# Pacing the mask loads, moving a data-dependent branch ahead of the expert loop, and letting the gather skip empty slots

### Which function is being tuned?

```python
x = x + _L0_attn_ref(_layernorm(x), Wq, Wk, Wv, Wo, bo)
x = x + _L0_ffn_ref(_layernorm(x), weight, scale, expert_masks, router_w)

# the feed-forward part
logits = jnp.einsum('bsd,ed->bse', x, router_w)
probs = jax.nn.softmax(logits, axis=-1)
top1_w, top1_idx = jnp.max(probs, axis=-1), jnp.argmax(probs, axis=-1)
w_q = jnp.clip(jnp.round(weight / THRESH), -1.0, 1.0)
w_scaled = w_q * scale[:, None]
for e_idx, mask_e in enumerate(expert_masks):          # 32 masks of 512 x 512 float32, 1 MB each
    y = jnp.einsum('bsi,oi->bso', x, w_scaled * mask_e)
    out = jnp.where((top1_idx == e_idx)[..., None], y * top1_w[..., None], out)
```

### What was edited?

Four things are changed together. (1) The range check of the gather now covers the 2048 token rows alone, so an empty slot moves nothing and its row buffer keeps what it held; the scratch loses its rows of zeros and the store that filled them. (2) A mask load waits for the later of its buffer coming free and a pace, `mask_due`: mask e for e > 13 waits until (e - 13) * 4 // 3 experts are multiplied. (3) On all five engines the flag is loaded and the branch taken ahead of the experts; on GpSimd it stands between the fifth gather and the sixth, and on SyncE ahead of mask 13 and its successors. (4) Those masks wait for the sixth gather's landing in place of the second's. The passed-over code changes buffers (row buffer 5 and the last mask buffer in place of 0), since the others already hold data.

```diff
+def mask_due(e, ready):
+    return (e - ready) * 4 // 3
...
+        OV = ROW_BUFS - 1
...
             def load_mask(e):
-                if e >= n_masks:
-                    sp.wait_ge(y_done, e - n_masks + 1)
+                due = max(e - n_masks + 1, mask_due(e, n_masks - len(free[3])))
+                if due > 0:
+                    sp.wait_ge(y_done, due)
                 sp.dma_start(mask[e % n_masks][:, :], masks[e]).then_inc(mask_in[e % n_masks], 16)
...
-            sp.dma_start(rows_d[B * T:B * T + P], empty_rows).then_inc(rows_cleared, 16)
...
             sp.wait_ge(late_stored, 32)
-            sp.wait_ge(row_landed[1], 16)
-            load_masks(len(free[3]))
-            load_masks(E - n_masks)
-
             sp.wait_ge(route, COUNTED)
             with sp.If(sp.value_load(overflow_i[0:1, 0:1], min_val=0, max_val=1) > 0):
...
+                sp.wait_ge(ov_stored, TILES * E + 1)
+            sp.wait_ge(row_landed[ROW_BUFS - 1], 16)
+            load_masks(E - loaded[0])
...
             pe.wait_ge(bank_read, EMPTIED[JOB[(HEADS, "rk", 2)]])
+            pe.wait_ge(route, COUNTED)
+            with pe.If(pe.value_load(overflow_i[0:1, 0:1], min_val=0, max_val=1) > 0):
...
             turn_rows(0)
             for e in range(E):
                 if e + 1 < E:
                     turn_rows(e + 1)
                 multiply(e)
-
-            pe.wait_ge(route, COUNTED)
-            with pe.If(pe.value_load(overflow_i[0:1, 0:1], min_val=0, max_val=1) > 0):
...
-            for e in range(E):
-                keep_rows(e)
             act.wait_ge(route, COUNTED)
             with act.If(act.value_load(overflow_i[0:1, 0:1], min_val=0, max_val=1) > 0):
...
+            for e in range(E):
+                keep_rows(e)
...
                 p.indirect_dma_start(row_in[i][:, :], None, rows_d,
-                                     bass.IndirectOffsetOnAxis(ap=slot_token[:, e:e + 1], axis=0)
-                                     ).then_inc(row_landed[i], 16)
-
-            pool.wait_ge(rows_cleared, 16)
+                                     bass.IndirectOffsetOnAxis(ap=slot_token[:, e:e + 1], axis=0),
+                                     bounds_check=B * T - 1, oob_is_err=False).then_inc(row_landed[i], 16)
+
...
             pool.wait_ge(placed, 1)
-            for e in range(ROW_BUFS):
+            for e in range(OV):
                 gather(e)
...
             pool.wait_ge(route, COUNTED)
             with pool.If(pool.value_load(overflow_i[0:1, 0:1], min_val=0, max_val=1) > 0):
...
+            gather(OV)
+            for e in range(E):
+                j = e % Y_BUFS
+                pool.wait_ge(y_added, e + 1)
+                p.indirect_dma_start(out_rows, bass.IndirectOffsetOnAxis(ap=slot_token[:, e:e + 1], axis=0), y[j][:, :],
+                                     None, bounds_check=B * T - 1, oob_is_err=False).then_inc(y_out[j], 16)
+                if e + ROW_BUFS < E:
+                    gather(e + ROW_BUFS)
```

More of the change, by code:

```diff
@@ L175 @@
 ROW_BUFS, Y_BANKS, Y_BUFS = 6, 2, 4
+def mask_due(e, ready):
+    return (e - ready) * 4 // 3
 def block_kernel(nc, x, w, wo, bo, cosines, sines, negslopes, reach_near, reach_far, ident_in, token_in, spare_in,
-                 slot_ids_in, expert_ids_in, earlier_in, empty_rows, router, weight, scale, masks, rows_d, out):
+                 slot_ids_in, expert_ids_in, earlier_in, router, weight, scale, masks, rows_d, out):
     ctx = ExitStack()
@@ L340, in block_kernel @@
         ctx_split_hi, ctx_split_lo = sem("ctx_split_hi"), sem("ctx_split_lo")
-        rows_cleared, x1_stored = sem("rows_cleared"), sem("x1_stored")
+        x1_stored = sem("x1_stored")
         routing_in, l2_normed = sem("routing_in"), sem("l2_normed")
@@ L458, in _ @@
             sp.wait_ge(late_stored, 32)
-            sp.wait_ge(row_landed[1], 16)
-            load_masks(len(free[3]))
-            load_masks(E - n_masks)
             sp.wait_ge(route, COUNTED)
             with sp.If(sp.value_load(overflow_i[0:1, 0:1], min_val=0, max_val=1) > 0):
-                sp.wait_ge(y_added, E)
                 with sp.Fori(0, TILES) as t:
                     sp.wait_ge(ov_stored, t * E + 1)
-                    sp.dma_start(row_in[0][:, :], rows_d[bass.ds(t * P, P)]).then_inc(ov_rows, 16)
+                    sp.dma_start(row_in[OV][:, :], rows_d[bass.ds(t * P, P)]).then_inc(ov_rows, 16)
                     with sp.Fori(0, E) as e:
                         sp.wait_ge(ov_stored, t * E + e + 1)
-                        sp.dma_start(mask[0][:, :], masks[bass.ds(e, 1)].rearrange("a p n -> (a p) n")
+                        sp.dma_start(mask[-1][:, :], masks[bass.ds(e, 1)].rearrange("a p n -> (a p) n")
                                      ).then_inc(ov_mask, 16)
+                sp.wait_ge(ov_stored, TILES * E + 1)
+            sp.wait_ge(row_landed[ROW_BUFS - 1], 16)
+            load_masks(E - loaded[0])
         @block.tensor
@@ L688, in turn_rows @@
                     pe.wait_ge(rows_copied, e - 1)
-                else:
-                    pe.wait_ge(route, COUNTED)
                 turn(ctx_ps[:, e % 2, :], row_in[e % ROW_BUFS][:, 0:D]).then_inc(rows_turned, 1)
@@ L703, in _ @@
             pe.wait_ge(bank_read, EMPTIED[JOB[(HEADS, "rk", 2)]])
+            pe.wait_ge(route, COUNTED)
+            with pe.If(pe.value_load(overflow_i[0:1, 0:1], min_val=0, max_val=1) > 0):
+                with pe.Fori(0, TILES) as t:
+                    pe.wait_ge(ov_rows, t * 16 + 16)
+                    turn(ctx_ps[:, 0, :], row_in[OV][:, 0:D]).then_inc(ov_turned, 1)
+                    pe.wait_ge(ov_copied, t + 1)
+                    pe.sem_inc(waited_pe, 1)
+                    with pe.Fori(0, E) as e:
+                        pe.wait_ge(ov_weighted, t * E + e + 1)
+                        for c in range(DC):
+                            last = mm(work[:, 0, :], row_t[:, 0, c * P:(c + 1) * P], mask[-1][:, c * D:(c + 1) * D],
+                                      start=c == 0, stop=c == DC - 1)
+                        last.then_inc(ov_y, 1)
+                pe.wait_ge(ov_idx, TILES * E * 3)
             turn_rows(0)
@@ L903, in keep_rows @@
                 f(row_t[:, e % 2, :], ctx_ps[:, e % 2, :], ACT.Copy).then_inc(rows_copied, 1)
-            for e in range(E):
-                keep_rows(e)
             act.wait_ge(route, COUNTED)
             with act.If(act.value_load(overflow_i[0:1, 0:1], min_val=0, max_val=1) > 0):
-                act.wait_ge(y_done, E)
                 with act.Fori(0, TILES) as t:
@@ L1263, in add_y @@
                                        in1=row_in[i][:, D:ROW], op0=ALU.mult, op1=ALU.add).then_inc(y_added, 1)
[L1265 to L1271, removed]
             with dve.If(dve.value_load(overflow_i[0:1, 0:1], min_val=0, max_val=1) > 0):
-                for j in range(Y_BUFS):
-                    dve.wait_ge(y_out[j], 16 * (E // Y_BUFS))
                 with dve.Fori(0, TILES) as t:
@@ L1280, in _ @@
                         dve.wait_ge(ov_mask, t * (16 * E) + e * 16 + 16)
-                        v.tensor_tensor(mask[0][:, :], mask[0][:, :], weight_ps, ALU.mult).then_inc(ov_weighted, 1)
+                        v.tensor_tensor(mask[-1][:, :], mask[-1][:, :], weight_ps, ALU.mult).then_inc(ov_weighted, 1)
                         v.tensor_scalar(odd[:, :], lowest[:, bass.ds(t, 1)], expert_ids[:, bass.ds(e, 1)],
@@ L1289, in _ @@
                         v.scalar_tensor_tensor(out=y[0][:, :], in0=work[:, 0, :], scalar=gate[:, bass.ds(t, 1)],
-                                               in1=row_in[0][:, D:ROW], op0=ALU.mult, op1=ALU.add).then_inc(ov_idx, 1)
+                                               in1=row_in[OV][:, D:ROW], op0=ALU.mult, op1=ALU.add).then_inc(ov_idx, 1)
+                dve.wait_ge(ov_stored, TILES * E + 1)
+            ahead = 3
+            for e in range(ahead):
+                apply_mask(e)
+            for e in range(E):
+                if e + ahead < E:
+                    apply_mask(e + ahead)
+                add_y(e)
         @block.gpsimd
@@ L1489, in _ @@
                         pool.sem_inc(ov_stored, 1)
+            gather(OV)
+            for e in range(E):
+                j = e % Y_BUFS
[4 more added lines that the diff above has]
+                    gather(e + ROW_BUFS)
+            for j in range(Y_BUFS):
+                pool.wait_ge(y_out[j], 16 * (E // Y_BUFS))
 STEPS_0 = [4 + 4 + 1 + 4, 26]
@@ L1518, in tables @@
         "expert_ids_in": spread * np.arange(E, dtype=np.float32)[None, :],
-        "earlier_in": np.triu(np.ones((P, P), np.float32), 1), "empty_rows": np.zeros((P, ROW), np.float32),
-    }
+        "earlier_in": np.triu(np.ones((P, P), np.float32), 1), }
 def kernel(**inputs):
@@ L1550 @@
             for k, v in arrays.items()}
-    args["rows_d"] = nc.dram_tensor("rows_scratch", (B * T + P, ROW), F32, kind="Internal").ap()
+    args["rows_d"] = nc.dram_tensor("rows_scratch", (B * T, ROW), F32, kind="Internal").ap()
```

### What did one profiled run look like?

One profiled execution on the slowest core, in us unless ns is written; L12 is line 12 of the kernel. 1 busy time (PEld: TensorE's weight loads), 2 busy tenths in 40 slices (PEclk: granted clock), 3 DMA queues, 4 the chain that ended last, 5 costly groups with the idle time before them and its releaser, 6 DMA issues. The chain is left out here.

```text
span 1217.5 us, 15824 instructions
## 1 busy us (share of the span) xinstructions
PE 1124.3 (92%) x5551; PEld 895.1 (74%) x5551; DVE 939.2 (77%) x1250; ACT 646.8 (53%) x833; POOL 829.2 (68%) x839
## 2 busy tenths in 40 slices
PE   4979999999999998989999999999999988697996
PEld 3868888888888887788888888888787776343443
DVE  7667888885888996758888888688886688775672
ACT  3366566664665666545666666556666653310110
POOL 3397887785878885587888888677876563143452
PEclk9989999999999998899999999999999999889999
DMA  5020001011011000000210001001001108799851
GB/s 207 19 87 18 27 18 27 18 26 36 10 26 27 18 18 18 18 27 18 94 27 18 27 18 35 21 15 26 27 19 34 53 9 363 284 392 417 314 170 46
DMA packets 31181, 93.53 MB, mean 77 GB/s; under 512 B 4839, under 2 KB 5351, under 8 KB 26864
## 3 DMA queue, kind: packets, MB, share of 16 engines
q1 hardware_dynamic: 22736, 67.28, 15.8%
q0 software_dynamic: 7168, 20.98, 5.0%
q10 hardware_dynamic: 1200, 4.26, 0.9%
HBM read 79.92 MB, written 17.30 MB: 80 GB/s over the span
## 5 line engine op out<-in xcount | busy, mean ns | idle before, releaser
L1350 POOL TENSOR_TENSOR psums<-psums,probs 128x512 f32<-128x512 f32 (+3 forms) x256 | 264.6, 1034 | 76.7 <-ACT probs L754 62.3
L751 ACT ACTIVATE probs<-probs 128x1024 f32<-128x1024 f32 (+1 forms) x160 | 155.9, 974 | 181.0 <-DVE probs L984 180.2
L990 DVE TENSOR_TENSOR p_lo<-probs,p_hi 128x1024 fp32r<-128x1024 f32 (+1 forms) x160 | 192.8, 1205 | 25.0 <-ACT p_hi L764 24.4
L1031 DVE SCALAR_TENSOR_TENSOR acc<-work,rinv,acc 128x512 f32<-128x512 f32 x248 | 179.9, 746 | 33.6 <-PE work L482 33.0
L764 ACT ACTIVATE p_hi<-probs 128x1024 fp32r<-128x1024 f32 (+1 forms) x160 | 155.1, 969 | 73.7 <-POOL probs L1340 52.0
L754 ACT ACTIVATE probs<-probs 128x1024 f32<-128x1024 f32 (+1 forms) x160 | 156.1, 976 | 5.1
L480 PE MATMUL work<-xt_hi,w_hi 128*128 128x512 f32 x320 | 130.9, 409 | 8.7 <-DVE xt_lo L1012 5.8
L480 PE MATMUL ctx_ps<-p_hi,v_hi 128*128 128x512 f32 (+3 forms) x384 | 131.5, 342 | 6.6 <-DVE p_lo L990 6.3
L480 PE MATMUL score_ps<-q_hi,k_hi 128*128 128x512 f32 (+3 forms) x384 | 133.9, 349 | 0.3 <-POOL k_lo L1328 0.3
L481 PE MATMUL score_ps<-q_lo,k_hi 128*128 128x512 f32 (+3 forms) x384 | 133.8, 348 | 0.0
L482 PE MATMUL score_ps<-q_hi,k_lo 128*128 128x512 f32 (+3 forms) x384 | 133.7, 348 | 0.0
(11 more groups left out here) (148 smaller groups left out, 2390.4 us busy)
## 6 DMA issues: line engine op xcount, KB each, us to landing
mask<-masks_dram SPq DMA_DIRECT2D x32, 1024.0 KB, 14.9
w_in<-w_dram SPq DMA_DIRECT2D x45, 256.0 KB, 2.7
wo_in<-wo_dram SPq DMA_DIRECT2D x32, 256.0 KB, 2.6
rows_scratch<-acc SPq DMA_DIRECT2D x2, 2048.0 KB, 7.9
rows_scratch<-late_rows ACTq DMA_DIRECT2D x2, 2048.0 KB, 15.9
acc<-x_dram SPq DMA_DIRECT2D x8, 256.0 KB, 5.2
acc<-x_dram SPq DMA_DIRECT2D x1, 2048.0 KB, 8.6
weight_t<-weight_dram SPq DMA_DIRECT2D x1, 1024.0 KB, 5.0
```

What stands on the lines that cost most here:

```text
L751: f(probs[:, s, 0:w_], probs[:, s, 0:w_], ACT.Tanh, scale=1.0 / (TANH_CAP * DH ** 0.5)).then_inc(tanhed, 1)
L990: v.tensor_tensor(p_lo[:, s, 0:w_], probs[:, c % P_SLOTS, 0:w_], p_hi[:, s, 0:w_].bitcast(F32), ALU.subtract).then_inc(p_split_lo, 1)
L1031: v.scalar_tensor_tensor(out=to, in0=work[:, i % 2, :], scalar=rinv[:, t:t + 1], in1=tile, op0=ALU.mult, op1=ALU.add).then_inc(bank_read, 1)
L1350: p.tensor_tensor(sums, sums, a, ALU.add).then_inc(p_added, 1)
```

### How fast was the old version?

| | |
|---|---|
| median of three runs | 1218.87 us (1217.4 to 1220.48) |
| the profiled execution's own time, and its span | 1219.42 us, 1217.5 us |
| TensorE matmuls busy in the span | 1124.3 us (92%) |
| VectorE, ScalarE, GpSimd busy | 939.2, 646.8, 829.2 us |
| granted TensorE clock, mean | 0.974 |
| first gather issued, last multiply ends | 1062.2 us, about 1206.7 us |
| gathers: 32, issue to landing, min / median / max | 4.2 / 6.7 / 21.8 us |

### What did the forecast say?

The prediction took TensorE to set the expert stage's pace, with full DMA engines and gathers queued behind mask loads before that. Sum: 1218.9 - 9.5 (loop) - 2.5 (end) + 1 (branch ahead) = 1208 us, range 1203 to 1213.

### Did it help?

The edit saved 1.3% of the run time.

The changed kernel takes 1202.37 us (median of four runs, 1199.65 to 1203.92) against 1218.13 us for the kernel before beside it: 15.8 us less, ratio 0.9865 with a 95% interval from 0.9842 to 0.9888. The ratios in this document are estimated from the single runs of a series and are not the quotients of the medians. The profiled execution took 1202.11 us with a span of 1200.3 us. A second series gave 1203.15 against 1219.02 us, ratio 0.9876 (0.9857 to 0.9895).

A forecast was written before the change was run, and what follows sets the result against it.

The forecast's parts named there:

- the waits for rows between 1090 and 1137 us: Expert loop: TensorE idle for 3.83 + 1.80 + 4.87 = 10.5 us while gathers queue behind mask loads.
- the halved bytes of the gather: Expert loop: 2048 tokens fill half of 4096 slots, so about half of the gather's bytes go; no separate gain given.
- the spread of the mask loads: Expert loop: three masks in four experts, so gathers land within their five experts of lead; no separate gain given.
- some 300 GB/s needed of 416: Expert loop: masks need some 200 GB/s, rows and results some 100, against the 416 seen.
- the loop's term: Expert loop: about 9.5 of the 10.5 us of idle TensorE come back.
- the 1 us held back: Expert loop: the part of the 10.5 us of idle TensorE not expected back, as about 9.5 was claimed.
- the time ahead of the first gather: Stage before the expert loop's first gather: the prediction gave no term for it.
- the flag and branch ahead of the loop: Ahead of the first multiply: each engine pays once, mostly while TensorE waits for first rows; 1 us more allowed.
- the end: The 10.5 us after the last multiply: without flag and branch, 2.5 us less.

### Why was the prediction right about the direction and too cautious about the size?

The kernel was forecast at 1208 us, within 1203 to 1213, and took 1202.37: faster, as forecast, but below the range.

**The main cause.** What the loop won comes from the pacing of the mask loads. From 1070 to 1137 us of the kernel before the DMA engines were full (share 1.00 to 1.02, over 400 GB/s), gathers took up to 21.8 us to land, and TensorE ran dry. With the pacing alone the expert loop fell from 136.5 to 124.5 us and the kernel to 1206.27 us, against 1217.97 beside it; the full change has the loop at 124.2 us.

**Right: where the time is lost.** The prediction put TensorE as the engine that sets the pace, the waits for rows between 1090 and 1137 us as the loss, and the queue behind mask loads as its cause. The trace after has TensorE busy in every microsecond of the loop, and the slowest gather at 11.7 us.

**Wrong in part: what ends the waits.** The prediction named the halved bytes of the gather beside the spread of the mask loads, and argued from bandwidth, some 300 GB/s needed of 416. With the range check alone, which halves those bytes, the loop stayed at 136.1 us, the slowest gather at 21.8 us, and the time at 1220.26 us. Halving the bytes left the packets at 7168, and the gathers waited as long, in one stretch at 312 GB/s with TensorE idle for 5.10 of 20 us; with the masks paced and all of the bytes, a stretch at 370 GB/s had TensorE idle for 0.19 of 20 us. With the masks paced, adding the range check moved the median from 1206.27 to 1205.27 us, less than these runs can tell. The Trainium skill, page "DMA: Bandwidth & Descriptors", section "Queues, rings and completion order", says that each DMA engine goes in turn to the queues that have work and drains a whole packet of each. The kernel before would agree in a stretch where both were backlogged (827 mask packets, 824 of GpSimd's), if the profile's packets are those of the page, which no run here shows; with the halved bytes the counts were 815 and 1066, so equal turns are not the whole account. What is shown is that unpaced mask loads hold the gathers up and that the gathers' own bytes do not; the exact rule of sharing was not isolated.

**The step that failed: the size of the loop's term.** The prediction read 10.5 us of idle TensorE and took 9.5 us back. The loop won 12.3 us. First, in the profiled execution no wait was left inside the loop, so the 1 us held back was not due (in a repeat one wait was left, and the loop took 125.3 us). Second, idle time understated the loss. In the kernel before, the loop has eight waits for rows, 10.6 us in all. Behind each of them the four transposes of the gathered rows take 0.66 us by themselves, where without a wait they begin while the multiply before them still ends and add 0.44 us. Eight times 0.22 are 1.8 us, and TensorE's busy time over the same 32 experts is 126.0 us before and 124.3 us after (the sums of its stretches), 1.7 us apart. 10.6 us of idle time and these 1.7 make the 12.3. This term was 2.8 us short, more than any other was off; a second one was put at nothing, the time ahead of the first gather (see the sum below), and there the cause stays open.

**Two smaller terms, opposite in sign.** One microsecond was allowed for the flag and branch ahead of the loop. In the full change it cost nothing: the first multiply started 7.8 us after the first gather's issue, and 7.9 before. (With the branch moved alone, the masks unpaced, the loop was 4.0 us longer, and why is open.) VectorE began its masks later, but inside the time in which TensorE waits for the first rows. For the end, 2.5 us were expected and 0.9 came (10.9 to 10.0 us; 1.3 where the range check and the pacing were already in). Most of those ten microseconds stayed when the branch had gone.

**The sum.** Measured terms give -12.3 - 0.2 - 0.9 = -13.4 us, which from 1218.1 us would be 1204.7, inside the range. That the median fell below 1203 took another 2.4 us, which no term that was shown accounts for; the prediction had none for the time ahead of the first gather. In the profiled pair 4.0 us come from there, where the two kernels run the same work apart from the store of zeros. Matched one by one, ScalarE's instructions start within 0.2 us of each other in both traces up to about 490 us (medians over 40 us each), and 3.9 us apart from 560 us on. The stretches around 500 us show what differs there (same columns as the stretches above). Before:

```profile
500.00:515.00 15.00, 13.36 (x57) 11.17 (x57) 8.93 (x13) 5.18 (x8) 8.63 (x9) 0.77 0.05 17
515.00:530.00 15.00, 13.40 (x66) 11.04 (x66) 12.07 (x17) 8.41 (x12) 9.40 (x9) 1.00 0.07 17
530.00:545.00 15.00, 12.40 (x80) 11.41 (x79) 6.22 (x9) 7.23 (x12) 14.52 (x16) 0.89 0.07 20
...
501.00:503.00 2.00, 0.61 (x6) 0.52 (x5) 0.76 (x2) 1.53 (x3) 1.92 (x3) 0.77 0.00 0
503.00:507.00 4.00, 3.75 (x9) 3.01 (x10) 2.52 (x4) 2.11 (x3) 3.79 (x5) 0.50 0.20 66
```

After:

```profile
500.00:515.00 15.00, 12.38 (x63) 10.24 (x63) 10.59 (x16) 7.76 (x11) 9.36 (x10) 1.00 0.06 19
515.00:530.00 15.00, 14.03 (x69) 11.56 (x69) 12.32 (x15) 7.84 (x11) 11.28 (x11) 1.00 0.06 18
530.00:545.00 15.00, 12.74 (x100) 12.48 (x101) 4.84 (x10) 5.82 (x12) 14.52 (x16) 1.00 0.12 37
...
501.00:503.00 2.00, 0.66 (x6) 0.58 (x6) 0.76 (x2) 1.48 (x3) 1.92 (x3) 1.00 0.00 0
503.00:507.00 4.00, 3.70 (x16) 3.10 (x17) 1.91 (x4) 2.17 (x3) 3.80 (x5) 1.00 0.23 70
```

The granted clock dropped to half (0.50, 1.2 GHz) for parts of two stretches before and for none after. From 501 to 503 us, ahead of the first drop, TensorE was busy for 0.61 of 2 us; after the change it was busy for 0.66 of the same 2 us, and the clock stayed at 1.00. The dropped store of zeros is not worth the difference: with it put back the changed kernel took 1204.01 us, against 1203.15 without. But the four traces with the store all have a mean clock of 0.77 from 500 to 515 us, and the four without it 1.00 or 0.89, so that it plays no part there is not shown. A second profile of the changed kernel reached its first gather 2.7 us later than the first, at 1061.1 us, with a mean clock of 0.97 from 495 to 545 us. So this stage varies by microseconds between executions of one kernel. The 13.4 us lie inside the repeat's interval (12.8 to 17.4 us, from its ratio) and 0.2 us outside the first one's (13.6 to 19.2); whether a small effect of the change on attention remains is open.

### What carries over to other kernels?

Before making a transfer smaller, look at what it queues behind: here pacing loads that were needed much later gave 11.9 of the 12.3 us that the loop won, while halving the gather's bytes without it gave nothing. A prefetch as early as buffers allow can starve the transfer that is needed next; issue it no faster than it is needed (here three masks for every four experts, with thirteen loaded ahead, the only pace that was tried). When pricing stalls of TensorE, compare the whole stretch with the undisturbed pace per step (32 times 3.88 us here), since the idle time between records shows only part of the loss.

### What did the runs show of the hardware that was not expected?

An empty slot passed over by the range check still counts as a packet in the profile. The GpSimd queue has 7168 packets with and without the check, and the whole execution has 2,032 more packets under 512 B. Kernel before:

```profile
DMA packets 31181, 93.53 MB, mean 77 GB/s; under 512 B 4839, under 2 KB 5351, under 8 KB 26864
```

Kernel after:

```profile
DMA packets 31150, 84.63 MB, mean 71 GB/s; under 512 B 6871, under 2 KB 7383, under 8 KB 26848
```

Issuing such a gather takes GpSimd no less time either: 1017 ns in the median against 967 ns (min/median/max in ns; before, then after).

```profile
L1458 POOL DMA_INDIRECT row_in<-rows_scratch,slot_token x32: 937/967/1191, 1062.2 to 1186.8; - x32
...
L1461 POOL DMA_INDIRECT row_in<-rows_scratch,slot_token x32: 986/1017/1250, 1058.4 to 1170.5; - x32
DMA to landing us min/median/max: 4.3/8.6/11.7
```

The median gather even lands later than before (8.6 us against 6.7), while the slowest is nearly twice as fast (11.7 against 21.8). That fits loads spread over the loop, of which every gather meets some and none meets a long queue, but it was not measured gather by gather.
